# Router tiles moved to PSUM, and 26 small filler products in the front end of a gated attention and mixture kernel

### What does this kernel compute?

```python
x = x + tanh(g_xattn[0]) * xattn(layernorm(x), ctx, ctx)    # gelu(x @ ctx.T) @ ctx, per batch
x = x + tanh(g_ffn[0]) * ffn(layernorm(x), ...)

def ffn(x):                                   # 16 experts of width 64
    s = sigmoid(x @ gate_kernel) + bias
    # 4 groups of 4 experts: the sum of a group's two best; the 2 best groups stay
    masked = where(score_mask > 0, s, 0.0)
    w, idx = top_k(masked, k=4)
    w = 2.5 * w / (w.sum(-1) + 1e-20)         # combine = w scattered to 16 columns
    inter = silu(x @ w_gate[e]) * (x @ w_up[e])
    y = sum_e combine[:, e] * (inter @ w_down[e])
    return y + silu(x @ sw_gate) * (x @ sw_up) @ sw_down
```

### Which lines change?

Ten scratch tiles of the router move from SBUF to columns 208 to 511 of `bank_l`; the group sums are kept in both memories, so that the comparisons read one operand from each. The pairwise maxima and minima become reductions over pairs. The logits of a batch wait for the router of the batch before, and the transposed context moves to `bank_g[0]`. The second context load is issued ahead of the gate's. 26 single bfloat16 products of 128 x 128 into `bank_l` stand at five places (eight at tick 50, three at 92, ten at 105, three at 125, two at 133), the warm-up has six products of 512 columns and not seven, and its operand is 128 columns wide and not 512. The list of ticks is new; its core:

```diff
 AT = {
-    "keep_warm": [],
-    "ctxT_pe": [53, 75, 113],
+    "keep_warm": [50, 50, 50, 50, 50, 50, 50, 50, 92, 92, 92, 105, 105, 105, 105, 105, 105, 105, 105, 105, 105, 125, 125, 125, 133, 133],
+    "ctxT_pe": [47, 77, 119],
-    "T1": [44, 49, 93, 244, 451],
+    "T1": [38, 43, 84, 237, 439],
-    "h": [61, 66, 106, 263, 475],
+    "h": [61, 64, 97, 256, 462],
-    "T2": [127, 132, 214, 396, 684],
+    "T2": [117, 130, 209, 398, 647],
-    "logits_pe": [177, 291, 466, 706],
+    "logits_pe": [172, 279, 471, 684],
-    "combT_pe": [271, 456, 683, 837],
+    "combT_pe": [264, 443, 652, 830],
...
-WARM_UP = 7
-FILL = 128
+WARM_UP = 6
...
-R_OPS = [0, 1, 2, 3, 1, 1, 2, 1, 1, 1, 1, 4, 5, 2, 1, 1]
+R_OPS = [0, 1, 2, 3, 1, 2, 2, 1, 1, 1, 1, 4, 5, 2, 1, 1]
...
-        filler = sb("filler", [P, S], BF16)
+        filler = sb("filler", [P, P], BF16)
...
+        masked = in_bank_l(208, J * EX).rearrange("p (j e) -> p j e", e=EX)
+        pmax, pmin = in_bank_l(288, J * EX // 2), in_bank_l(328, J * EX // 2)
+        top, sec_a = in_bank_l(368, J * (NG + 1)), in_bank_l(388, J * (NG + 1))
+        gs = in_bank_l(408, J * (NG + 1)).rearrange("p (j g) -> p j g", g=NG + 1)
+        eq = in_bank_l(428, J * NG * NG).rearrange("p (j g h) -> p j g h", g=NG, h=NG)
+        rank = in_bank_l(492, J * (NG + 1)).rearrange("p (j g) -> p j g", g=NG + 1)
+        den = in_bank_l(388, J)
+        num = in_bank_l(428, J * E).rearrange("p (j e) -> p j e", e=E)
...
             act_e.dma_start(ctx_sb[:, 0], ctx_in[0]).then_inc(ctx_first[0], 16)
+            act_e.dma_start(ctx_sb[:, 1], ctx_in[1]).then_inc(ctx_first[1], 16)
             act_e.dma_start(gates[:, 0:1], g_xattn.partition_broadcast(P)).then_inc(gates_in, 16)
-            act_e.dma_start(ctx_sb[:, 1], ctx_in[1]).then_inc(ctx_first[1], 16)
...
-                    dve.tensor_tensor(pmax[:], pairs[:, 0], pairs[:, 1], ALU.max).then_inc(r_step, 1)
+                    dve.tensor_reduce(pmax, pairs, AX.X, ALU.max).then_inc(r_step, 1)
...
-                    dve.tensor_tensor(gs[:].rearrange("p j g -> p (j g)"), top[:], sec[:], ALU.add).then_inc(r_step, 1)
+                    dve.tensor_tensor(in_bank_l(408, J * (NG + 1)), top, sec[:], ALU.add).then_inc(r_step, 1)
+                    dve.tensor_tensor(gs_s[:].rearrange("p j g -> p (j g)"), top, sec[:], ALU.add).then_inc(r_step, 1)
...
-                    own = gs[:, :, 0:NG].unsqueeze(3).broadcast_to([P, J, NG, NG])
+                    own = gs_s[:, :, 0:NG].unsqueeze(3).broadcast_to([P, J, NG, NG])
...
-                    dve.tensor_scalar(den2[:], den[:], 1e-20, 1.0 / ROUTE_SCALE, ALU.add, ALU.mult).then_inc(r_step, 1)
-                    dve.scalar_tensor_tensor(num[:], rep[:, :, 0:E], PICKED, masked[:, :, 0:E], ALU.is_equal, ALU.mult).then_inc(r_step, 1)
+                    dve.tensor_scalar(den2[:], den, 1e-20, 1.0 / ROUTE_SCALE, ALU.add, ALU.mult).then_inc(r_step, 1)
+                    dve.scalar_tensor_tensor(num, rep[:, :, 0:E], PICKED, masked[:, :, 0:E], ALU.is_equal, ALU.mult).then_inc(r_step, 1)
...
-            def warm_up(n, columns):
+            def keep_clock(n):
 
                 for _ in range(n):
-                    pe.matmul(bank_g[0][:, 0:columns], filler[:, 0:P], filler[:, 0:columns], start=True, stop=True)
+                    pe.matmul(bank_l[:, 0:P], filler[:], filler[:], start=True, stop=True)
...
             def logits(b):
                 pe.wait_ge(xl_ready, LAST_UNIT[b] + 1)
+                if b:
+                    pe.wait_ge(r_step, R_ALL * b)
...
-                    last = pe.transpose(bank_l[:, n * C:(n + 1) * C], ctx_c[:, n], ident[0:C, 0:C])
+                    last = pe.transpose(bank_g[0][:, n * C:(n + 1) * C], ctx_c[:, n], ident[0:C, 0:C])
```

More of the change, by code:

```diff
@@ L44 @@
 AT = {
-    "keep_warm": [],
-    "ctxT_pe": [53, 75, 113],
[L47 to L50, removed]
-    "T1": [44, 49, 93, 244, 451],
-    "xnT": [55, 59, 100, 251, 461],
-    "h": [61, 66, 106, 263, 475],
[L54 to L60, removed]
@@ L61 @@
-    "rstd2": [101, 115, 170, 357, 594],
-    "norm2_dve": [112, 126],
-    "T2": [127, 132, 214, 396, 684],
[L64 to L74, removed]
@@ L75 @@
-    "w_hi": [123, 126, 139, 167, 170, 173, 263, 266, 280],
-    "w_lo": [137, 144, 151, 187, 211, 218, 269, 276, 286],
-    "logits_pe": [177, 291, 466, 706],
-    "logits": [203, 305, 490, 720],
-    "router": [188, 207, 209, 224, 228, 230, 232, 236, 243, 245, 248, 250, 255, 263, 266, 268, 302, 309, 312, 315, 319, 326, 328, 337, 355, 362, 370, 373, 387, 398, 418, 441, 478, 493, 496, 499, 507, 514, 521, 546, 566, 592, 595, 623, 643, 660, 663, 673, 717, 723, 725, 728, 732, 734, 742, 773, 776, 778, 793, 796, 800, 808, 816, 823],
@@ L85 @@
-    "scale": [0, 342, 374, 387, 400, 429, 442, 454, 467, 467, 522, 535, 555, 611, 624, 636, 649, 662, 662, 749, 762, 782, 794, 824, 837, 849, 862, 916, 928, 948, 961, 991, 1003, 1016, 1028, 1028],
+    "keep_warm": [50, 50, 50, 50, 50, 50, 50, 50, 92, 92, 92, 105, 105, 105, 105, 105, 105, 105, 105, 105, 105, 125, 125, 125, 133, 133],
+    "ctxT_pe": [47, 77, 119],
+    "ctxT": [58, 80, 137],
+    "stats1": [33, 46, 60, 171, 375],
+    "rstd1": [41, 54, 73, 192, 388],
+    "gates": [75],
+    "T1": [38, 43, 84, 237, 439],
@@ new lines @@
+    "xnT": [55, 59, 90, 244, 445],
+    "h": [61, 64, 97, 256, 462],
+    "gelu": [65, 70, 104],
+    "silu_set": [298],
+    "aT_pe": [69, 74, 121],
+    "aT": [75, 79, 128],
+    "attend": [79, 88, 136, 302, 548],
+    "residual": [86, 97, 146, 314, 559],
+    "stats2": [91, 102, 154, 333, 566],
+    "rstd2": [99, 112, 167, 356, 579],
+    "norm2_dve": [110, 123],
+    "T2": [117, 130, 209, 398, 647],
+    "x_hi": [121, 134, 215, 404, 662],
+    "x_lo": [134, 138, 227, 410, 668],
+    "norm1": [None, None, None, 220, 409],
@@ new lines @@
+    "square": [None, None, None, 269, 496],
+    "z": [None, None, None, 275, 502],
+    "tanh": [None, None, None, 282, 510],
+    "a": [None, None, None, 292, 530],
+    "norm2": [None, None, 188, 374, 597],
+    "small": [124],
+    "small_dve": [190],
+    "gk_lo": [128],
+    "w_hi": [95, 113, 139, 142, 163, 166, 170, 274, 295],
+    "w_lo": [130, 137, 144, 184, 209, 216, 223, 279, 300],
+    "logits_pe": [172, 279, 471, 684],
+    "logits": [186, 293, 485, 698],
+    "router": [183, 191, 195, 199, 204, 205, 208, 212, 225, 233, 235, 238, 242, 250, 253, 255, 290, 298, 300, 304, 313, 321, 324, 349, 352, 354, 361, 364, 368, 386, 401, 416, 481, 487, 490, 494, 520, 522, 525, 529, 536, 565, 577, 601, 605, 633, 636, 638, 695, 701, 704, 708, 729, 731, 734, 742, 756, 758, 769, 772, 776, 789, 792, 794],
@@ new lines @@
+    "combT_pe": [264, 443, 652, 830],
+    "combT": [267, 450, 655, 833],
+    "gate_up": [144, 158, 181, 195, 222, 242, 265, 288, 311, 325, 338, 361, 375, 411, 425, 480, 520, 534, 557, 579, 593, 616, 653, 720, 734, 748, 762, 793, 807, 840, 889, 903, 925, 975, 989, 1002],
+    "silu": [158, 173, 203, 208, 236, 251, 277, 299, 320, 333, 347, 389, 394, 452, 486, 491, 529, 543, 565, 588, 613, 657, 667, 729, 743, 757, 770, 802, 834, 848, 898, 912, 934, 984, 998, 1011],
+    "mul": [165, 185, 213, 219, 256, 262, 284, 307, 327, 343, 355, 395, 402, 458, 508, 514, 538, 550, 579, 595, 619, 674, 680, 736, 750, 763, 783, 809, 841, 855, 905, 934, 941, 991, 1004, 1018],
@@ L86 @@
+    "scale": [0, 331, 343, 373, 405, 417, 430, 442, 455, 455, 514, 596, 609, 621, 634, 646, 659, 671, 671, 718, 731, 751, 763, 793, 806, 818, 831, 896, 909, 929, 941, 971, 984, 999, 1012, 1012],
     "ah": [None, None, None, None, None, None, None, None, None, None, None, None, None, None, None, None, None, None, None, None, None, None, None, None, None, None, None, None, None, None, None, None, None, None, None, None],
     "al": [None, None, None, None, None, None, None, None, None, None, None, None, None, None, None, None, None, None, None, None, None, None, None, None, None, None, None, None, None, None, None, None, None, None, None, None],
-    "down": [218, 364, 388, 401, 457, 483, 506, 515, 524, 583, 592, 628, 637, 646, 688, 697, 715, 724, 788, 811, 820, 828, 852, 861, 870, 879, 902, 952, 961, 970, 1020, 1029, 1038, 1047, 1056, 1064],
@@ L89 @@
-    "finish": [535, 735, 932, 1071, 1075],
-    "centre": [42, 55],
+    "down": [213, 352, 389, 402, 444, 453, 493, 502, 511, 570, 607, 630, 638, 667, 676, 693, 702, 711, 775, 784, 821, 831, 853, 862, 871, 880, 917, 939, 948, 957, 966, 1016, 1025, 1034, 1043, 1052],
+    "finish": [544, 722, 927, 1058, 1063],
+    "centre": [39, 52],
 }
@@ L199, in flamingo_block @@
         rth = sb("rth", [P, J * E])
[L200 to L204, removed]
         sec_b = sb("sec_b", [P, J * (NG + 1)])
         sec = sb("sec", [P, J * (NG + 1)])
-        gs = sb("gs", [P, J, NG + 1])
         gt = sb("gt", [P, J, NG, NG])
-        eq = sb("eq", [P, J, NG, NG])
-        rank = sb("rank", [P, J, NG + 1])
-        masked = sb("masked", [P, J, EX])
         top8 = sb("top8", [P, J, 8])
         rep = sb("rep", [P, J, EX])
```

(72 more changed lines are left out.)

### What does the profiler show before the change?

One profiled execution on the slowest core, in us unless ns is written; L12 is line 12 of the kernel. 1 busy time (PEld: TensorE's weight loads), 2 busy tenths in 40 slices (PEclk: granted clock), 3 DMA queues, 4 the chain that ended last, 5 costly groups with the idle time before them and its releaser, 6 DMA issues.

```text
span 113.3 us, 2049 instructions
## 1 busy us (share of the span) xinstructions
PE 105.0 (93%) x649; PEld 88.7 (78%) x649; DVE 73.6 (65%) x266; ACT 45.6 (40%) x105; POOL 61.3 (54%) x81
## 2 busy tenths in 40 slices
PE   4887899968998989999999999999999999999990
PEld 1466598844885878889989898998899998988980
DVE  2688789698899997338999387676990224504202
ACT  2642986967633374562422712414322024224000
POOL 3445558913404798960842995009448908534920
PEclk9999999999999999999999999999999999999999
DMA  2769930000049970004998000059990058790002
GB/s 79 188 157 227 284 122 3 6 3 0 12 143 237 206 166 0 0 12 179 243 204 200 14 0 0 12 158 231 218 230 4 12 182 229 196 216 17 0 0 93
DMA packets 13007, 12.69 MB, mean 112 GB/s; under 512 B 5649, under 2 KB 8133, under 8 KB 12997
## 3 DMA queue, kind: packets, MB, share of 16 engines
q1 hardware_dynamic: 12080, 12.39, 44.1%
q10 hardware_dynamic: 917, 0.18, 0.8%
HBM read 11.38 MB, written 1.18 MB: 111 GB/s over the span
## 4 chain that ended last, share of the span: by engine, by line
PE 46%; DMA 13%; POOL 12%; issue 10%; DVE 6%; ACT 4%; SPq 4%; POOLq 1%; ACTq 1%; DVEq 0%
PE bank_y L923 17%; DMA cb<-combine_weights 8%; POOL act L413 6%; POOL w_lo L402 4%; PE bank_g L880 4%; PE bank_g L878 4%; PE bank_g L879 4%; SPq L339 4%; DMA ctx_sb<-in_ctx_dram 4%; PE bank_u L878 3%; PE bank_u L880 3%; PE bank_u L879 3%; POOL rstd L394 2%; PE bank_t L821 2%; DMA combine_weights<-combT 2%
## 5 line engine op out<-in xcount | busy, mean ns | idle before, releaser
L413 POOL TENSOR_TENSOR act<-act,cb 128x512 f32<-128x512 f32 x32 | 40.3, 1285 | 28.2 <-DMA cb<-combine_weights 24.5
L736 DVE TENSOR_TENSOR act<-sg,bank_u 128x512 f32<-128x512 f32 x36 | 24.3, 681 | 21.5 <-PE bank_u L880 13.2
L531 ACT ACTIVATE sg<-bank_g 128x512 f32<-128x512 f32 x36 | 21.2, 595 | 38.2 <-PE bank_g L880 38.1
L923 PEld LDWEIGHTS bank_y<-w_raw,act 128*128 128x128 f32 x252 | 30.9, 192 | 2.6 <-POOL act L413 1.2
L923 PE MATMUL bank_y<-w_raw,act 128*128 128x128 f32 x252 | 32.4, 276 | 0.4 <-POOL act L413 0.3
L878 PE MATMUL bank_g<-xh,w_lo 128*128 128x512 f32 (+1 forms) x37 | 16.2, 437 | 0.7 <-DVE act L736 0.7
L878 PE MATMUL bank_u<-xh,w_lo 128*128 128x512 f32 (+1 forms) x37 | 14.4, 389 | 0.0
L880 PE MATMUL bank_u<-xl,w_hi 128*128 128x512 f32 (+1 forms) x37 | 14.4, 389 | 0.0
L879 PE MATMUL bank_u<-xh,w_hi 128*128 128x512 f32 (+1 forms) x37 | 14.4, 389 | 0.0
L880 PE MATMUL bank_g<-xl,w_hi 128*128 128x512 f32 (+1 forms) x37 | 14.4, 388 | 0.0
L879 PE MATMUL bank_g<-xh,w_hi 128*128 128x512 f32 (+1 forms) x37 | 14.3, 387 | 0.0
(11 more groups left out here) (118 smaller groups left out, 132.9 us busy)
## 6 DMA issues: line engine op xcount, KB each, us to landing
cb<-combine_weights SPq DMA_DIRECT2D x8, 512.0 KB, 8.0
cb<-combine_weights SPq DMA_DIRECT2D x16, 128.0 KB, 3.0
cb<-combine_weights SPq DMA_DIRECT2D x8, 256.0 KB, 4.4
xt<-in_x_dram SPq DMA_DIRECT2D x3, 256.0 KB, 4.3
out_dram<-ot SPq DMA_DIRECT2D x3, 256.0 KB, 7.6
w_raw<-in_L_ffn_w_gate_dram SPq DMA_DIRECT2D x4, 128.0 KB, 5.3
w_raw<-in_L_ffn_w_up_dram SPq DMA_DIRECT2D x4, 128.0 KB, 4.6
w_raw<-in_L_ffn_w_down_dram SPq DMA_DIRECT2D x2, 256.0 KB, 4.0
```

What stands on the lines that cost most here:

```text
L413: pool.tensor_tensor(act[:, d % RING], act[:, d % RING], cb[:, b % 2, k - 1], ALU.mult).then_inc(act_scaled, 1)
L531: act_e.activation(sg[:, i % 3], bank_g[i % 2][:], ACT.Silu).then_inc(sg_ready, 1)
L736: dve.tensor_tensor(act[:, i % RING], sg[:, i % 3], bank_u[i % 2][:], ALU.mult).then_inc(act_ready, 1)
L923: part = pe.matmul(out_bank(v)[:, j * H:(j + 1) * H], act[:, d % RING, j * P:(j + 1) * P], w_raw[:, k, 2], start=first and j == j0, stop=l ...
```

### How fast was the old version?

| | before |
| --- | --- |
| median of 3 runs | 115.82 us (114.5 to 120.61) |
| profiled execution | 115.0 us, span 113.3 us |
| TensorE busy | 105.0 us (93%) |
| VectorE busy | 73.6 us (65%) |
| ScalarE busy | 45.6 us (40%) |
| GpSimd busy | 61.3 us (54%) |
| granted TensorE clock | 1.00 in every stretch to 100 us, 0.98 after |
| issue of the gate's DMA on ScalarE's queue (L432), in the chain | 0.37 us |

### What was predicted before the run?

The prediction took TensorE to bound the kernel from about 15 us on. It summed 0.5 + 0.4 + 0.4 - 0.2 = 1.1 us, from 115.8 to 114.7, and 0.3 more for a smaller spread: 114.4 us, range 112.6 to 116.2.

### Did it help?

Run time went down by 3.0%.

| | before | after |
| --- | --- | --- |
| median | 116.31 us (114.5 to 120.61, 6 runs) | 111.73 us (111.49 to 112.19, 6 runs) |
| ratio | | 0.970, interval 0.963 to 0.976 |
| profiled execution | 115.0 us, span 113.3 us | 112.19 us, span 110.5 us |
| TensorE busy | 105.0 us (93%) | 106.0 us (96%) |
| VectorE busy | 73.6 us (65%) | 66.1 us (60%) |

The ratio leaves out the executions of before that lie over 1.5% above its fastest; with all of them the medians differ by 4.6 us (a ratio of 0.961). The spans of the two profiled executions differ by 2.8 us. The kernel before scatters over 6.1 us and the changed one over 0.7 us.

What follows compares the result with a forecast made beforehand.

Steps and rivals of the forecast that it cites:

- within 2%: Whole kernel: measured time within 2% of the kernel before, chance 0.63; faster by over 2% had 0.30, slower 0.07.
- 0.5 us for the router: Router: only VectorE work that delays a product TensorE waits for counts, by the trace about 0.5 us.
- 0.4 us for the list: Order of work: the reordered list should close another 0.4 us.
- the fillers raise nothing there: TensorE's clock: granted 1.00 already in the profile, so the filler products can only steady the timed runs.
- charged them 0.2 us: Filler products: 26 of 128 columns cost 2.8 us at the warm-up's rate, mostly inside waits; 0.2 us charged.
- 0.3 us for a smaller spread: Timed runs, spread from 114.5 to 120.6 us: some 0.3 us more gain if the spread shrinks.
- 8 us of stretch on VectorE: Router steps on VectorE: stretched steps hold 8 us in all; most goes if VectorE and GpSimd sharing SBUF causes it.
- 1 us for slower reads and writes in PSUM: Router on VectorE: reads and writes in PSUM give perhaps 1 us of the gain back.
- The front end: Ahead of the scores: second context load issued 0.37 us sooner, TensorE gaps of 0.33 and 0.73 us; 0.4 us expected.
- strongest way to a slower kernel: Slow-rate fillers push back each stage's first products while PSUM reads lengthen the last router pass: 117.5 us; over 2% slower 0.07.

### Why the prediction came out short

The prediction was 114.4 us with a range from 112.6 to 116.2 us, and "within 2%" as the likeliest case. Measured were 111.73 us against 116.31 us, faster by 3.0% (0.970, interval 0.963 to 0.976); 111.73 us lies below the range, and a second set of runs gave 112.2 us, below it too.

**The main cause: 3.0 us of TensorE's waits behind the front end, closed by the new order of work and by the router in PSUM.** Take the first product of 512 columns and the last down product, before and then after:

```profile
16.12 0.39 PE L878 MATMUL bank_g<-xh,w_lo 128*128 128x512 f32 x1
...
109.92 0.61 PE L923 MATMUL bank_h<-w_raw,act 128*128 128x128 f32 x4
```

```profile
16.32 0.39 PE L890 MATMUL bank_g<-xh,w_lo 128*128 128x512 f32 x1
...
107.09 0.61 PE L936 MATMUL bank_h<-w_raw,act 128*128 128x128 f32 x4
```

From one start to the other it is 93.80 us before and 90.77 us after, and TensorE ran at full pace in both stretches. Four gaps (0.89, 0.31, 0.40 and 0.31 us) and some 0.6 us between the last products make 2.5 of the 3.0 us. The same distance in the other profiles parts the two causes:

| kernel | first product of 512 columns to last down product |
| --- | --- |
| before | 93.80 us |
| before, router in PSUM | 92.75 us |
| before, router in PSUM and fillers | 92.25 us |
| changed, router back in SBUF | 91.97 us |
| changed (two profiles) | 90.77 and 90.80 us |
| changed, without fillers | 90.72 us |
| changed, twelve warm-up products and no fillers | 91.22 us |

The router in PSUM is worth 1.2 us in the new order and 1.1 to 1.6 us in the old one. The new order is worth 1.8 us with the router in SBUF and 1.5 to 2.0 us with it in PSUM. In the new order the fillers change nothing here. Before with the fillers alone (95.50 us) is not in the table, as TensorE lost 1.46 us to a late load in that execution. Each distance is of one profile, and the two of the changed kernel agree within 0.03 us. **This was the step that failed:** the prediction gave these waits 0.5 us for the router and 0.4 us for the list, 0.9 us in all, though the trace of before showed four gaps of 1.91 us. That is 2.1 of the 2.7 us by which it fell short.

**The second cause: the fillers, which bring TensorE's clock up earlier.** Taken out of the changed kernel, they leave 115.75 us, 3.5 to 4.0 us more (with the changed kernel in other sets of runs). In the profile of that kernel the products of the attention run at half pace, eight of them in 1.96 us and not 1.09 us, up to 19.4 us, and the first product of 512 columns starts 3.6 us later. Put into the kernel before by themselves, they give 115.33 us beside 117.58 us. Here a second step failed: the prediction said that "the fillers raise nothing there" since the granted clock was 1.00 in the profile, charged them 0.2 us, and gave 0.3 us for a smaller spread. It had the spread from 114.5 to 120.6 us in hand. The profile showed an execution of 115.0 us, in which the clock had risen early; it could not show what the longer ones lose. That the executions of before over 117 us are ones with a late clock is argued from these runs, as none of them was profiled. A rival is on record: in before with the fillers, an execution of 116.77 us had its clock up early, and TensorE waited 1.46 us at 88.5 us for GpSimd, which had waited for a late load of `cb`.

Whether the fillers work by filling the gaps was open. Twelve warm-up products in place of six, and no fillers, gave 112.97 us with a scatter of 0.6 us and full pace through open gaps of up to 0.82 us. So work ahead of the gaps does it too, and the place in the waits is worth up to 0.8 us more, as the first gate product starts at 14.83 us and not at 15.48 us. The Trainium skill (TensorE: Matmul & The Clock Gate, Part 1: The HAM clock gate) says that "the default state is throttled, and activity releases the throttle", and that the moment of it varies from run to run. The trace agrees: in the warm-up of six products each took about 0.42 us (2.5 us from the first of them to the first transpose), and the rise fell before 4.4 us in the profile of before, between 5.9 and 6.6 us in that of the changed kernel and at 19.4 us in the one without fillers.

**The router in PSUM: right in its mechanism, too small in its size.** The prediction put 8 us of stretch on VectorE and 0.5 us of it on the path. VectorE was busy 7.5 us less, 66.1 us and not 73.6 us. With the router back in SBUF the changed kernel took 113.27 us, 1.1 to 1.5 us more than in its own two sets of runs, and its profile is 1.2 us longer behind the front end. In the old order the router in PSUM alone gave 117.31 us beside 117.58 us: its 1.1 us of the table above does not stand out of a scatter of 4.4 us. The cause of the stretch is seen where a step of VectorE meets a multiplication of GpSimd. In this timeline of the kernel before, the step in L701 (equal group sums times a constant mask) takes 1.27 us and ends at 35.68 us, at the end of GpSimd's multiplication (35.60 us); the product of silu and up then comes late, and TensorE waits 0.40 us for it:

```profile
34.31 1.29 POOL L413 TENSOR_TENSOR act<-act,cb 128x512 f32<-128x512 f32 x1 [4.50 <-DMA cb<-combine_weights]
34.41 1.27 DVE L701 TENSOR_TENSOR eq<-eq,before 128x64 f32<-128x64 f32 x1
...
35.60 0.68 DVE L736 TENSOR_TENSOR act<-sg,bank_u 128x512 f32<-128x512 f32 x1
```

In the changed kernel the comparisons run in the middle of such a multiplication, at full pace, and the product follows before it ends:

```profile
32.97 1.30 POOL L416 TENSOR_TENSOR act<-act,cb 128x512 f32<-128x512 f32 x1 [1.53 <-DMA cb<-combine_weights]
...
33.17 0.22 DVE L701 TENSOR_TENSOR gt<-bank_l,gs_s 128x64 f32<-128x64 f32 x1
33.32 0.22 DVE L702 TENSOR_TENSOR bank_l<-bank_l,gs_s 128x64 f32<-128x64 f32 x1
33.60 0.69 DVE L740 TENSOR_TENSOR act<-sg,bank_u 128x512 f32<-128x512 f32 x1
```

Nowhere after does a router step wait for GpSimd to end: the product of L725 takes 216 to 220 ns in all four batches, and took 210 to 1390 ns before. GpSimd's own multiplication is as long as it was, 1285 and 1287 ns. The Trainium skill (SBUF — State Buffer, Who interferes with whom) says that a VectorE instruction with two inputs in SBUF contends with a GpSimd instruction that reads SBUF, that the port pair they share is an exclusive lock, and that the order of issue decides who blocks. The trace agrees: the step issued 0.10 us after the multiplication ended with it. The step on 4 elements has one input only and was stretched as well (1.16 and 1.33 us in two of four batches); with that input in PSUM it was not. The prediction's 1 us for slower reads and writes in PSUM was not there: the product went from 210 ns in its best case to 218 ns, and the comparisons from 211 to 224 ns; only the reductions that replaced pairwise maxima are longer, 244 and not 202 ns.

**The reordered list: 0.4 us forecast, 1.8 us measured behind the front end.** Fillers and router in the old order gave 114.38 us, and the changed kernel 112.2 us on the same chip. Of these 2.2 us about 1.5 lie behind the first product of 512 columns (92.25 and 90.77 us), and 0.68 us ahead of the first gate product, where the changed kernel also has one warm-up product less and starts the warm-up 0.39 us earlier, as its filler operand of 128 columns is set in 165 ns and not in 485 ns. The two gaps of TensorE of 0.89 us at 25 us and 0.31 us at 28 us stayed with the old order whatever the router did (0.73 and 0.34 us with it in PSUM), and went with the new one, also with the router in SBUF; in it the split of the second batch starts at 23.34 us and not at 24.17 us. The prediction priced the list without naming a gap that it would close.

**The front end: 0.4 us forecast, 0.5 us where the clock rose early.** The changed kernel's first gate product came 0.19 us later than before in its profile, 14.83 and not 14.64 us, as the first eight fillers ran at half pace. In the profile of the changed kernel with the router in SBUF the clock was up by 4.1 us, and the first gate product came at 14.14 us, 0.50 us sooner than before with the fillers in place. The prediction's strongest way to a slower kernel, fillers at the slow rate that push the first products back, is what the profile of the changed kernel shows, and it costs 0.44 us at the first scores.

The parts add up behind the front end: 1.8 us for the order and 1.2 us for the router are the 3.0 us. By the medians they do not: taken out one by one they cost 3.5 to 4.0 us (fillers), 1.1 to 1.5 us (router) and 2.2 us (order), and the whole gain is 4.6 us. The new list came with a warm-up shorter by one product, so without fillers it has less ahead of the attention than the old one, and part of what the fillers give in it may only make up for that; no run parts the two.

### What carries over to other kernels?

List the waits of the engine that bounds the kernel one by one, and ask of each whether the change closes it: here four gaps and a late tail held 2.5 of the 3.0 us. When the times of one kernel scatter by 5% and its profile shows one of its shorter executions, find out what the others do before pricing a change by that profile; the pace of equal products tells TensorE's clock. A front end that only works in short pieces should be given enough TensorE work, ahead of it or in its waits, that its clock rises early: both ways of doing it cut the scatter here, to 0.7 and 0.6 us. Small VectorE steps beside long GpSimd multiplications are worth moving so that one of their inputs, or the only one of a step like the division here, lies in PSUM, above all those in front of a product that TensorE waits for.

### What was not expected of the hardware?

- The column of the granted clock read 1.00 from 5 to 15 us in an execution whose products ran at half pace until 19.4 us: 256 columns each 0.21 us, and each 0.12 us behind it.
- A step on 4 elements per partition took 170 ns or up to 1328 ns before, by whether GpSimd was in a multiplication of 1.29 us; with its input in PSUM it took 130 to 161 ns.
- Through gaps of 0.82 us (once the clock was up) the products kept full pace.
- A load of `cb` (512 KB) landed 10.6 us after its issue in one execution, where loads of its size had a median of 8.0 us in the profile of before, and TensorE lost 1.46 us by it.
